# Attention scores: q's high and low parts stacked on the two halves of the partitions, keys on both halves, two score passes for a group of heads instead of three

## The chip, the cores and the metric

One Trainium2 chip, one NeuronCore. The metric is the device time of one execution in microseconds (us). TensorE is called PE in the rows, VectorE DVE, ScalarE ACT, GpSimd POOL; SP issues the DMAs; PEld is TensorE's load of the stationary operand.

## The reference, cut to what matters

One decoder layer in fp32 on x of 2 x 1024 x 256: a Mamba-2 block with its gated MLP, then cross attention on a context of 2 x 77 x 256, then an FFN with int weights, each followed by a layer norm. The change is in the cross attention:

```python
q = (xq @ Wq.T + bq).reshape(B, N, HEADS, HEAD_DIM).transpose(0, 2, 1, 3)   # 16 heads of 16
k = (xk @ Wk.T + bk).reshape(B, M, HEADS, HEAD_DIM).transpose(0, 2, 1, 3)   # M = 77
scores = jnp.einsum('bhnd,bhmd->bhnm', q, k) * scale
weights = jax.nn.softmax(scores, axis=-1)
```

## The kernel before

The 2048 tokens are 16 tiles of 128, four tiles to a block. Each engine has its own program, written out by hand in order; semaphores tie them together.

**Two-part products.** A product in fp32 accuracy is made of fp32r matmuls on a high part (the value rounded) and a low part (the remainder): `split_product` issues high x high, high x low and low x high into one bank. So q, transposed, stands in `qT_high` and `qT_low`: 256 rows as two slabs `m` of 128 partitions. The keys stand in `keys_high` and `keys_low`, per batch and slab a block-diagonal matrix: 128 rows and 8 heads x 77 columns, with zeros (by `head_mask`) in the rows of the other heads, so that one matmul of 128 x 308 gives the scores of a group `g` of four heads.

**Early, the keys.** After its second input block TensorE makes keys and values (`fill_kv`), VectorE adds the bias and masks the keys (`drain_kv`, L1067, four instructions, then two for the values, L1073). SP waits for these, stores the values to memory (L468) and, when stored, loads them back in another layout (L476, L478). GpSimd multiplies them by a mask (L581, `values`) and then sums the convolution's halo (L549, L554), for which VectorE waits at the first instruction of a later convolution (L1103).

**The query stage.** For each block of 512 tokens: TensorE transposes the block (L1654), ScalarE takes its high part (`hT_high`, L775), VectorE the low part (`hT_low`, L1087), TensorE makes q by 12 matmuls (six for each slab, into banks 2 and 3), ScalarE adds the bias into `qT_high` (`add_bias`, L980) and VectorE makes `qT_low` (`add_bias_low`, L1328). TensorE starts a slab of the next block when VectorE has released its bank (`q_low_ready`). VectorE's program has the low parts of block i+1's input ahead of `add_bias_low(i)`.

**The attention.** TensorE's program for tile n: transpose the first two fills of the probabilities of tile n-2 (L1754, eight), `scores(n, 0)`, transpose tile n-3's output (L1788, two), transpose the third fill (L1754, two), `scores(n, 1)`, weigh the values of tile n-2 (L1767, 20 matmuls), project tile n-3 (six matmuls). `scores` is two groups into two banks. VectorE takes the maximum and subtracts it (L1352, L1356), ScalarE makes the exponentials (L1011). ScalarE's program for the tile: copy fills 0 and 1 out of PSUM (`probT`, L1004), copy the transposed output (`attT_high`, L996), copy fill 2 (L1004), two exponentials. `weigh_values` waits for all three copies. After the exponentials of tiles 6 to 9 ScalarE also has a cast of the FFN's weights (L1026, L1029).

```python
            for n in range(TILES + 3):
                if 2 <= n < TILES + 2:
                    drain_probT(n - 2, 0), drain_probT(n - 2, 1)
                if n >= 3:
                    drain_attT(n - 3)
                if 2 <= n < TILES + 2:
                    drain_probT(n - 2, 2)
                if n < TILES:
                    exponentials(n, 0), exponentials(n, 1)
```

Of the kernel before, what the change touches and what calls it, by code (L numbers as in the profile page):

```python
# [21 lines left out]
BATCH, LENGTH, DIM = 2, 1024, 256  # L22
TOKENS = BATCH * LENGTH
# [34 lines left out]
HALF_HEADS = HEADS // 2  # L58
GROUP_HEADS = 4
HALF_ROWS = HALF_HEADS * CTX  # L60
HALF_CHUNKS = -(-HALF_ROWS // P)
# [28 lines left out]
_at = 0  # L90
for _name, _n in [("ident", P), ("upper", P), ("later", P), ("ones", P), ("head_mask", P // HD),
                  ("chunk_mask", ATT_CHUNKS * CHUNK_HEADS), ("carry", BLOCKS)]:
    CON[_name] = slice(_at, _at + _n)
    _at += _n
# [27 lines left out]
def decoder_program(nc, d):  # L122
# [8 lines left out]
    with ctx:  # L131
# [35 lines left out]
        after_mixer = ExitStack()  # L167
        keys_high = [sb(f"keys_high{b}", KD, P // HD, CTX, dtype=f32r, life=after_mixer) for b in range(BATCH)]
        ffn_down_high = sb("ffn_down_high", PAIRS, DIM, dtype=f32r, life=after_mixer)
# [15 lines left out]
        later_high = sb("later_high", P, dtype=f32r)  # L185
        keys = [sb(f"keys{b}", KD, P // HD, CTX, life=split_stage) for b in range(BATCH)]
        split_stage.close()
        keys_low = [sb(f"keys_low{b}", KD, P // HD, CTX, dtype=f32r) for b in range(BATCH)]
        values = [sb(f"values{b}", ATT_CHUNKS, CHUNK_HEADS, VW) for b in range(BATCH)]
# [96 lines left out]
        attention = ExitStack()  # L286
        qT_high = sb("qT_high", KD, TOKENS, dtype=f32r, life=attention)
        qT_low = sb("qT_low", KD, TOKENS, dtype=f32r, life=attention)
        attention.close()
# [88 lines left out]

        query_hT_filled, query_hT_ready, query_hT_split = (sem(f"query_hT_{what}") for what in ("filled", "ready", "split"))
        q_filled, q_high_ready, q_low_ready = sem("q_filled"), sem("q_high_ready"), sem("q_low_ready")  # L380
        wq_high_ready, wq_low_ready = sem("wq_high_ready"), sem("wq_low_ready")
# [46 lines left out]
        def down_bank(p, i, t):  # L428

            return (6, 7, 0, 1)[t] if p is ffn and i == BLOCKS - 1 else 6 + t % 2  # L430

        def per_head(a, n):

            return a.unsqueeze(2).broadcast_to([P, a.shape[1], n])
# [11 lines left out]
        def _(sp):  # L446
# [19 lines left out]
            for b in range(BATCH):  # L466
                sp.wait_ge(kv_drained, BATCH * KD + b + 1)
                sp.dma_start(d["v_rows"][b].rearrange("h m e -> m h e"), v_sb[b][0:CTX]).then_inc(v_stored, 16)  # L468
            sp.wait_ge(v_stored, 16 * BATCH)
            sp.wait_ge(memory_set, 5)  # L470
# [280 lines left out]
        def _(act_e):  # L751
# [207 lines left out]
            for i in range(BLOCKS):  # L959
                mlp_gates(i, 0)  # L960
                if i < BLOCKS - 1:
                    square_hs(i + 1)
                mlp_gates(i, 1), mlp_main(i, 0), mlp_gates(i, 2), mlp_main(i, 1)
                if i == 1:
                    act_e.wait_ge(att_loaded, 32)
                    nc.scalar.copy(wq_high, wq).then_inc(wq_high_ready, 1)
                    nc.scalar.copy(wo_high, wo).then_inc(wo_high_ready, 1)
                if i == BLOCKS - 1:
                    for b in range(BATCH):
                        nc.scalar.copy(keys_high[b], keys[b]).then_inc(keys_high_ready, 1)  # L970
                mlp_gates(i, 3), mlp_main(i, 2)
                if i < BLOCKS - 1:
                    drain_high(mlp.hT_filled, mlp.hT_ready, hT_high[(i + 1) % 2], i + 1)
                mlp_gates(i, 4), mlp_main(i, 3), mlp_gates(i, 5), mlp_main(i, 4), mlp_main(i, 5)


            def add_bias(i):
                for m in range(KD):
                    act_e.wait_ge(q_filled, KD * i + m + 1)
                    nc.scalar.activation(qT_high[:, m, BLOCK * i:BLOCK * (i + 1)], bank(2 + m), ACT.Identity,  # L980
                                         bias=vec[:, VEC["bq"]][:, m:m + 1]).then_inc(q_high_ready, 1)

# [59 lines left out]
        def _(dve):  # L1042
# [17 lines left out]
            def drain_kv():  # L1060
# [3 lines left out]
                for b in range(BATCH):  # L1064
                    for m in range(KD):
                        q = KD * b + m
                        nc.vector.scalar_tensor_tensor(  # L1067
                            keys[b][:, m], per_row(psum[:, q * CTX:(q + 1) * CTX], P // HD), vec[:, VEC["bk"]][:, m:m + 1],
                            per_head(head_mask, CTX), ALU.add, ALU.mult).then_inc(kv_drained, 1)
                dve.wait_ge(memory_set, 5)  # L1070
# [370 lines left out]
        def _(pe):  # L1441
# [65 lines left out]
            def fill_z(i, t):  # L1507
# [6 lines left out]
                if (i, t) == (2, 0):  # L1514
                    pe.wait_ge(kv_drained, BATCH * KD + BATCH)
                for half, (at, columns) in enumerate(((0, HALF_Z + SSM_HEADS), (HALF_Z + SSM_HEADS, HALF_Z))):
# [222 lines left out]
            pe.wait_ge(mlp.summed, TILES)  # L1739
            pe.wait_ge(q_low_ready, KD * BLOCKS)  # L1740
            pe.wait_ge(keys_low_ready, BATCH)
# [30 lines left out]
            def scores(n, half):  # L1772
# [76 lines left out]
def constants():  # L1849
# [7 lines left out]
    con[:, CON["ones"]] = 1.0  # L1857
    con[:, CON["head_mask"]] = row // HD == np.arange(P // HD)[None, :]
    for j in range(ATT_CHUNKS):
# [72 lines left out]
```

## Time and profile before

| | us |
|---|---|
| median of three runs | 608.55 (606.77, 608.55, 608.70) |
| the profiled execution | 606.66, of which its span 604.9 |
| TensorE busy | 533.1 (88% of the span) |
| VectorE, ScalarE, GpSimd busy | 377.6, 265.4, 249.9 |
| mean granted TensorE clock | 0.953 of full speed |

The chain of work that ended last lies on TensorE for 67% of the span, on VectorE for 11%, GpSimd 6%, ScalarE 5%. A share over the whole span says little here: the stages have different limits. In time from the span's start the keys are made at 58 to 65 us, the query stage runs from 343 to 386, the attention from 386 to 487, the FFN from there to the end.

### The profile page before, as it was taken

What the parts mean: (1) busy time and instruction counts of PE and PEld (TensorE: products, weight loads), DVE (VectorE), ACT (ScalarE), POOL (GpSimd) and SP (SyncE); (2) the same over time, 40 slices, a digit from 0 to 9 for tenths busy, and PEclk for the clock granted to TensorE, in tenths of its full rate; (3) what the DMA queues carried; (4) which work ended last, traced back from release to release, by engine and by line L of the source; (5) the groups of instructions that cost most, each with busy time, mean ns of one, the idle gap of its engine ahead of it and who ended that gap; (6) DMA issues with size and microseconds to landing.
All of it is one profiled execution on the core that took longest, in us unless ns stands there. A gap on an engine that the chain in (4) does not pass through costs nothing.

```text
span 604.9 us, 9085 instructions
## 1 busy us (share of the span) xinstructions
PE 533.1 (88%) x3220; PEld 455.8 (75%) x3220; DVE 377.6 (62%) x656; ACT 265.4 (44%) x525; POOL 249.9 (41%) x237
## 2 busy tenths in 40 slices
PE   2989996899999968797999796689999989999994
PEld 1878885677667756686887585589999978988884
DVE  2738747699999997536062407677887635556252
ACT  5777567534444365415041502455655524133140
POOL 1351026999899955618051903000160015243251
PEclk9989998899999998999699978999999989999998
DMA  9000302000000023000000000000000000011011
GB/s 319 16 2 2 23 1 98 0 2 0 0 0 0 0 85 159 0 1 1 1 1 1 0 1 0 1 1 2 2 1 2 1 1 1 1 37 35 1 36 35
DMA packets 11597, 13.08 MB, mean 22 GB/s; under 512 B 5418, under 2 KB 9770, under 8 KB 11306
## 3 DMA queue, kind: packets, MB, share of 16 engines
q1 hardware_dynamic: 11562, 12.62, 6.4%
q8 instruction: 22, 0.36, 0.3%
q14 instruction: 13, 0.11, 0.1%
HBM read 10.35 MB, written 2.26 MB: 21 GB/s over the span
## 4 chain that ended last, share of the span: by engine, by line
PE 67%; DVE 11%; issue 7%; POOL 6%; ACT 5%; DMA 1%; DVEq 1%; ACTq 0%; SPq 0%; POOLq 0%
PE psum L1445 51%; PE psum L1767 5%; POOL act_low L701 3%; PE psum L1640 3%; PE psum L1754 2%; DVE work L1196 1%; PE psum L1486 1%; DVE work L1212 1%; DMA wide<-in_win 1%; POOL keys_low L723 1%; DVE hT_low L1087 1%; DVE work L1168 1%; DVE work L1203 1%; PE psum L1654 1%; DVE work L1192 1%
## 5 line engine op out<-in xcount | busy, mean ns | idle before, releaser
L701 POOL TENSOR_TENSOR act_low<-late,act_high 128x512 fp32r<-128x512 f32 (+1 forms) x48 | 69.4, 1449 | 40.4 <-ACT act_high L942 40.4
L934 ACT ACTIVATE late<-psum 128x512 f32<-128x512 f32 (+1 forms) x48 | 28.7, 598 | 127.5 <-PE psum L1445 127.5
L1256 DVE TENSOR_TENSOR late<-psum,stream 128x256 f32<-128x256 f32 x32 | 13.4, 425 | 76.5 <-PE psum L1445 69.8
L1282 DVE TENSOR_TENSOR late<-late,psum 128x512 f32<-128x512 f32 x44 | 30.0, 685 | 46.1 <-PE psum L1445 38.7
L1112 DVE SCALAR_TENSOR_TENSOR work<-psum,vec,work 128x509 f32<-128x509 f32 (+2 forms) x72 | 48.3, 740 | 0.0
L514 POOL TENSOR_SCALAR block_in_rstd<-cross_mean_var 128x4 f32<-128x4 f32 x4 | 0.8, 193 | 113.9 <-DVE cross_mean_var L1390 113.7
L514 POOL TENSOR_SCALAR block_rstd<-block_mean_var 128x4 f32<-128x4 f32 x8 | 1.6, 194 | 97.4 <-DVE block_mean_var L1265 97.4
L1445 PE MATMUL psum<-mlp_down_high,act_high 128*128 128x256 f32 x96 | 33.7, 352 | 8.1 <-POOL act_low L701 8.1
L1640 PEld LDWEIGHTS psum<-work 128*128 128x128 f32 x256 | 29.8, 191 | 14.0 <-DVE work L1196 12.1
L1445 PE MATMUL psum<-work 128*128 128x512 f32 (+2 forms) x86 | 36.5, 527 | 3.4 <-ACT work L895 2.5
L1445 PE MATMUL psum<-hT_high,ffn_gu_high 128*128 128x512 f32 x96 | 38.6, 402 | 0.5 <-DVE stream L1380 0.5
L1445 PE MATMUL psum<-hT_high,ffn_gu_low 128*128 128x512 f32 x96 | 38.1, 397 | 0.0
L1767 PEld LDWEIGHTS psum<-values,probT 128*128 128x128 f32 (+1 forms) x320 | 37.4, 191 | 0.8 <-ACT probT L1004 0.8
L1445 PE MATMUL psum<-hT_low,ffn_gu_high 128*128 128x512 f32 x96 | 37.9, 395 | 0.0
L1445 PE MATMUL psum<-hT_high,mlp_gu_high 128*128 128x512 f32 x88 | 36.1, 411 | 1.9 <-DVE hT_low L1087 1.9
L1767 PE MATMUL psum<-values,probT 128*128 128x51 f32 (+2 forms) x320 | 37.1, 273 | 0.5 <-ACT probT L1004 0.5
L1011 ACT ACTIVATE prob<-prob 128x616 f32<-128x616 f32 x32 | 23.0, 718 | 32.5 <-DVE prob L1356 32.5
L630 POOL TENSOR_SCALAR_AFFINE_SELECT parts<-work 128x2048 fp32r<-128x2048 f32 x16 | 35.9, 2241 | 2.0
L1445 PE MATMUL psum<-hT_low,mlp_gu_high 128*128 128x512 f32 x88 | 35.2, 400 | 0.0
L1445 PE MATMUL psum<-hT_high,mlp_gu_low 128*128 128x512 f32 x88 | 35.0, 398 | 0.0
L1352 DVE TENSOR_REDUCE late<-psum 128x8 f32<-128x616 f32 x32 | 25.4, 793 | 14.7 <-PE psum L1445 14.7
L942 ACT CAST act_high<-late 128x512 fp32r<-128x512 f32 (+1 forms) x48 | 29.5, 614 | 9.5 <-DVE late L1282 8.1
(218 smaller groups left out, 1639.0 us busy)
## 6 DMA issues: line engine op xcount, KB each, us to landing
stream<-in_x SPq DMA_DIRECT2D x4, 512.0 KB, 7.9
out<-late SPq DMA_DIRECT2D x4, 512.0 KB, 2.9
ffn_gu<-in_ffn_gu SPq DMA_DIRECT2D x1, 1536.0 KB, 7.9
mlp_gu<-in_mlp_gu SPq DMA_DIRECT2D x1, 1408.0 KB, 6.0
wide<-in_win SPq DMA_DIRECT2D x1, 768.0 KB, 5.7
mlp_down<-in_mlp_down SPq DMA_DIRECT2D x1, 768.0 KB, 4.2
ffn_down<-in_ffn_down SPq DMA_DIRECT2D x1, 768.0 KB, 9.3
wide<-in_win SPq DMA_DIRECT2D x1, 520.0 KB, 6.5
```

Of the source, the lines that this page charges most:

```text
L630: nc.gpsimd.affine_select(out=a_upper.rearrange("p a h t -> p (a h) t"), in_=per_head(a_step.rearrange("p a h -> p (a h)"), P), compare_op ...
L701: nc.gpsimd.tensor_tensor(act_low[0:rows, m, :], act[0:rows, m % 2, :], act_high[0:rows, m, :].bitcast(f32), ALU.subtract).then_inc(p.act_ ...
L934: nc.scalar.activation(silu_gate[0:rows, m % 2, :], bank(2 + 2 * (m % 2))[0:rows], ACT.Silu) \
L942: nc.scalar.copy(act_high[0:rows, m, :], act[0:rows, m % 2, :]).then_inc(p.act_high_ready, 1)
L1011: nc.scalar.activation(prob[:, n % 2, heads, :], prob[:, n % 2, heads, :], ACT.Exp, scale=float(HD) ** -0.5) \
L1112: nc.vector.scalar_tensor_tensor(conv[:, m + u, shift:], psum[:, at + 512 * u:at + 512 * u + BLOCK - shift], conv_w[:, conv_place[m + u], ...
L1256: nc.vector.tensor_tensor(summed[:, t, :], bank(down_bank(p, i, t), DIM), stream[:, BLOCK_TILES * i + t, :], ALU.add).then_inc(p.summed, 1)
L1282: nc.vector.tensor_tensor(act[:, m % 2, :], silu_gate[:, m % 2, :], bank(3 + 2 * (m % 2)), ALU.mult) \
L1352: nc.vector.tensor_reduce(top, scores, AX.X, ALU.max).then_inc(max_ready, 1)
L1445: last = nc.tensor.matmul(out, lhsT, rhs, start=k == 0, stop=k == len(pairs) - 1)
L1640: last = nc.tensor.matmul(bank(4)[:, h * HEAD_DIM:(h + 1) * HEAD_DIM], decay[:, h, :], xdt[:, h, :], start=True, stop=True)
L1767: last = nc.tensor.matmul(bank(6)[:, at:at + count * VW], probT[0:rows, j, :], values[b][0:rows, j, 0:count, :].rearrange("p h e -> p (h e)"),
```

## The change

q has one tile, `q_pairs`: for each group `g` of four heads (64 rows of q) one half of the partitions holds the high part and the other half the low part. ScalarE writes the high part to the half where the rows stand in PSUM (`group_rows(g)`), VectorE the low part to the other half. The keys of a group are made on their own half and copied to the other half by four DMAs; `keys_high` and `keys_low` then have each group's keys on both halves. A group's scores are two matmuls, `q_pairs` with `keys_high` and with `keys_low`, over all 128 partitions: high x high + low x high, then high x low + low x low.

```diff
-        qT_high = sb("qT_high", KD, TOKENS, dtype=f32r, life=attention)
-        qT_low = sb("qT_low", KD, TOKENS, dtype=f32r, life=attention)
+        q_pairs = sb("q_pairs", GROUPS, TOKENS, dtype=f32r, life=attention)
...
+        def group_rows(g, other=False):
+            at = GROUP_ROWS * ((g + other) % 2)
+            return slice(at, at + GROUP_ROWS)
...
+            for b in range(BATCH):
+                for g in range(2):
+                    sp.dma_start(keys[b][group_rows(g, other=True), g::2], keys[b][group_rows(g), g::2]) \
+                        .then_inc(keys_paired, 16)
             sp.wait_ge(v_stored, 16 * BATCH)
...
                 if i == BLOCKS - 1:
+                    act_e.wait_ge(keys_paired, 16 * 2 * BATCH)
                     for b in range(BATCH):
                         nc.scalar.copy(keys_high[b], keys[b]).then_inc(keys_high_ready, 1)
...
                     act_e.wait_ge(q_filled, KD * i + m + 1)
-                    nc.scalar.activation(qT_high[:, m, BLOCK * i:BLOCK * (i + 1)], bank(2 + m), ACT.Identity,
-                                         bias=vec[:, VEC["bq"]][:, m:m + 1]).then_inc(q_high_ready, 1)
+                    for g in (2 * m, 2 * m + 1):
+                        rows = group_rows(g)
+                        nc.scalar.activation(q_pairs[rows, g, BLOCK * i:BLOCK * (i + 1)], bank(2 + m)[rows], ACT.Identity,
+                                             bias=vec[rows, VEC["bq"]][:, m:m + 1]).then_inc(q_high_ready, 1)
...
-                    for m in range(KD):
-                        q = KD * b + m
+                    for g in range(GROUPS):
+                        q, rows = KD * b + g // 2, group_rows(g)
...
-                    dve.wait_ge(q_high_ready, KD * i + m + 1)
-                    nc.vector.scalar_tensor_tensor(qT_low[:, m, tokens], bank(2 + m), vec[:, VEC["bq"]][:, m:m + 1],
-                                                   qT_high[:, m, tokens].bitcast(f32), ALU.add, ALU.subtract) \
-                        .then_inc(q_low_ready, 1)
+                    for g in (2 * m, 2 * m + 1):
+                        rows = group_rows(g)
+                        dve.wait_ge(q_high_ready, GROUPS * i + g + 1)
+                        nc.vector.scalar_tensor_tensor(q_pairs[group_rows(g, other=True), g, tokens], bank(2 + m)[rows],
+                                                       vec[rows, VEC["bq"]][:, m:m + 1],
+                                                       q_pairs[rows, g, tokens].bitcast(f32), ALU.add, ALU.subtract) \
+                            .then_inc(q_low_ready, 1)
...
-                    need(pe, q_low_ready, KD * (i - 1) + m + 1)
+                    need(pe, q_low_ready, GROUPS * (i - 1) + 2 * m + 2)
...
-                    at = (g % 2) * GROUP_HEADS
-                    last = split_product(bank(g, GROUP_HEADS * CTX), [(
-                        [q[:, half, tokens] for q in (qT_high, qT_low)],
-                        [k[b][:, half, at:at + GROUP_HEADS, :].rearrange("p h m -> p (h m)") for k in (keys_high, keys_low)])])
+                    last = product(bank(g, GROUP_HEADS * CTX), [
+                        (q_pairs[:, g, tokens], k[b][:, g].rearrange("p h m -> p (h m)")) for k in (keys_high, keys_low)])
```

TensorE's program in a tile of the attention, before, from the transposes of `att` (L1788) over the third fill (L1754) and the second pass of scores to the first matmul on the values:

```order
L1788 MATMUL psum<-con,late 128x128 [waits cross_summed,att_ready]
...
L1754 MATMUL psum<-con,prob 128x128 [waits probT_ready,prob_ready]
...
L1445 MATMUL psum<-keys_high,qT_high 128x308 [waits shifted]
L1445 MATMUL psum<-keys_low,qT_high 128x308
L1445 MATMUL psum<-keys_high,qT_low 128x308
...
L1767 MATMUL psum<-values,probT 128x34 [waits att_ready,probT_ready]
```

The same place after (the dots stand for second rows of the same work, and for the second group's three rows before and two rows here):

```order
L1805 MATMUL psum<-con,late 128x128 [waits cross_summed,att_ready]
...
L1773 MATMUL psum<-con,prob 128x128 [waits probT_ready,prob_ready]
...
L1464 MATMUL psum<-keys_high,q_pairs 128x308 [waits shifted]
L1464 MATMUL psum<-keys_low,q_pairs 128x308
...
L1786 MATMUL psum<-values,probT 128x34 [waits att_ready,probT_ready]
```

A pass of scores has four matmuls where it had six; nothing else on TensorE moved. VectorE's program in the query stage, from the statistics of the last MLP block to the first maximum, before:

```order
L1265 BN_AGGR block_mean_var<-block_stats 128x2 x4
L1087 TENSOR_TENSOR hT_low<-psum,hT_high 128x512 x2
L1328 SCALAR_TENSOR_TENSOR qT_low<-psum,vec,qT_high 128x512 x2
L1273 TENSOR_SCALAR stream<-late,block_mean_var,block_rstd 128x256 x4
...
L1328 SCALAR_TENSOR_TENSOR qT_low<-psum,vec,qT_high 128x512 x4
L1352 TENSOR_REDUCE late<-psum 128x8
```

and after:

```order
L1281 BN_AGGR block_mean_var<-block_stats 128x2 x4
L1103 TENSOR_TENSOR hT_low<-psum,hT_high 128x512 x2
L1346 SCALAR_TENSOR_TENSOR q_pairs<-psum,vec,q_pairs 64x512 x4
L1289 TENSOR_SCALAR stream<-late,block_mean_var,block_rstd 128x256 x4
...
L1346 SCALAR_TENSOR_TENSOR q_pairs<-psum,vec,q_pairs 64x512 x8
L1371 TENSOR_REDUCE late<-psum 128x8
```

(Where three dots stand, two rows of `hT_low` and one block of q's low parts read as above.) Each block has four instructions on 64 partitions where it had two on 128, as many columns each; ScalarE's `add_bias` likewise. On SP's queue the four copies of the keys come behind the stores of the values and ahead of their loads:

```order
L475 DMA v_rows<-work 77x16x17 [waits kv_drained] x2
L478 DMA keys<-keys 64x2x308 x4
L487 DMA work<-v_rows 128x4x17 [waits memory_set,v_stored]
L489 DMA work<-v_rows 104x17
```

Before, the loads (L476) followed the stores (L468) directly.

## Rows read from the trace of the kernel before

**Rows 1.** Busy time of a stretch, middle of the attention: PE, PEld, DVE, ACT, POOL, granted clock, DMA.
```profile
398.30:433.50 35.20, 35.20 (x298) 35.19 (x298) 26.39 (x47) 20.43 (x38) 0.00 (x0) 1.00 0.01 2
```

**Rows 2.** Chain of work that ended last, one tile: start, duration, work.
```profile
404.55 0.87 PE psum L1754 x8
405.43 0.85 PE psum L1445 x6
...
410.50 0.87 PE psum L1754 x8
```

**Rows 3.** Timeline of that tile's second half: start, duration, engine, line, operation.
```profile
406.11 0.38 PE L1788 MATMUL psum<-con,late 128*128 128x128 f32 x2
...
406.53 0.37 ACT L996 CAST attT_high<-psum 128x256 fp32r<-128x256 f32 x1 [0.43 <-PE psum L1788]
...
406.80 0.38 ACT L1004 COPY probT<-psum 128x256 f32<-128x256 f32 x1
...
407.27 1.00 PEld L1767 LDWEIGHTS psum<-values,probT 128*128 128x128 f32 x8
```

**Rows 4.** Timeline behind the last scores, where TensorE waits for the third copy.
```profile
483.74 0.40 ACT L1004 COPY probT<-psum 128x256 f32<-128x256 f32 x1
...
484.19 0.41 PEld L1767 LDWEIGHTS psum<-values,probT 128*128 128x128 f32 x3 [0.79 <-ACT probT L1004]
```

**Rows 5.** Timeline of ScalarE, a cast of the FFN's weights and the copies behind it.
```profile
422.38 1.03 ACT L1026 CAST ffn_gu_high<-ffn_gu 128x1024 fp32r<-128x1024 f32 x1
423.31 1.07 ACT L1004 COPY probT<-psum 128x512 f32<-128x512 f32 x2
```

**Rows 6.** Timeline of PEld, the scores of the attention's second tile.
```profile
389.22 0.19 PEld L1445 LDWEIGHTS psum<-keys_high,qT_high 128*128 128x128 f32 x1 [1.13 <-DVE prob L1356]
```

**Rows 7.** Chain of work that ended last, q's matmuls of two blocks.
```profile
367.74 4.51 PE psum L1445 x12
...
375.43 3.04 PE psum L1445 x12
```

**Rows 8.** Timeline of the query stage, TensorE and VectorE.
```profile
367.74 0.76 PE L1445 MATMUL psum<-hT_high,wq_high 128*128 128x512 f32 x1 [3.01 <-DVE qT_low L1328]
...
374.54 1.40 DVE L1328 SCALAR_TENSOR_TENSOR qT_low<-psum,vec,qT_high 128x512 fp32r<-128x512 f32 x2
...
375.43 0.47 PE L1445 MATMUL psum<-hT_high,wq_high 128*128 128x512 f32 x1 [2.31 <-DVE qT_low L1328]
...
385.46 0.75 DVE L1328 SCALAR_TENSOR_TENSOR qT_low<-psum,vec,qT_high 128x512 fp32r<-128x512 f32 x1 [0.65 <-ACT qT_high L980]
```

**Rows 9.** Groups by shape, count, then busy us and mean ns: ScalarE and VectorE.
```profile
L934 ACT ACTIVATE late<-psum 128x512 f32<-128x512 f32 x9 | 5.4, 598 | 38.8 <-PE psum L1445 38.8
...
L934 ACT ACTIVATE late<-psum 48x512 f32<-48x512 f32 x2 | 1.2, 592 | 3.3 <-PE psum L1445 3.3
...
L1282 DVE TENSOR_TENSOR late<-late,psum 128x512 f32<-128x512 f32 x44 | 30.0, 685 | 46.1 <-PE psum L1445 38.7 <-POOL act_low L701 7.2
...
L1285 DVE TENSOR_TENSOR late<-late,psum 48x512 f32<-48x512 f32 x4 | 2.8, 690 | 4.2 <-ACT late L934 3.7 <-POOL act_low L701 0.6
```

**Rows 10.** Busy time of two stretches of the query stage, columns as in the first group.
```profile
367.70:371.00 3.30, 3.26 (x8) 2.62 (x9) 3.30 (x4) 0.00 (x0) 3.30 (x3) 0.50 0.00 0
375.40:386.40 11.00, 6.96 (x32) 5.29 (x33) 4.64 (x7) 4.57 (x7) 0.00 (x0) 1.00 0.00 0
```

**Rows 11.** Timeline early, VectorE and GpSimd around the keys and the halo.
```profile
60.67 3.16 DVE L1067 SCALAR_TENSOR_TENSOR keys<-psum,vec,con 128x616 f32<-128x616 f32 x4 [1.82 <-PE psum L1445]
...
65.99 0.17 DVE L1100 COPY work<-psum 128x6 f32<-128x6 f32 x1 [1.50 <-ACT work L792]
...
81.70 0.22 POOL L554 TENSOR_TENSOR work<-work 128x18 f32<-128x18 f32 x1
...
89.34 0.17 DVE L1103 TENSOR_TENSOR work<-work 128x6 f32<-128x6 f32 x1 [5.00 <-ACT work L792]
```

**Rows 12.** DMA issues: size, median us to landing.
```profile
ffn_down<-in_ffn_down SPq DMA_DIRECT2D x1, 768.0 KB, 9.3
```

More of the change, by code:

```diff
@@ L59 @@
 GROUP_HEADS = 4
+GROUPS = HEADS // GROUP_HEADS
+GROUP_ROWS = GROUP_HEADS * HD
 HALF_ROWS = HALF_HEADS * CTX
@@ L90 @@
 _at = 0
-for _name, _n in [("ident", P), ("upper", P), ("later", P), ("ones", P), ("head_mask", P // HD),
+for _name, _n in [("ident", P), ("upper", P), ("later", P), ("ones", P), ("head_mask", GROUP_HEADS),
                   ("chunk_mask", ATT_CHUNKS * CHUNK_HEADS), ("carry", BLOCKS)]:
@@ L167, in decoder_program @@
         after_mixer = ExitStack()
-        keys_high = [sb(f"keys_high{b}", KD, P // HD, CTX, dtype=f32r, life=after_mixer) for b in range(BATCH)]
+        keys_high = [sb(f"keys_high{b}", GROUPS, GROUP_HEADS, CTX, dtype=f32r, life=after_mixer) for b in range(BATCH)]
         ffn_down_high = sb("ffn_down_high", PAIRS, DIM, dtype=f32r, life=after_mixer)
@@ L185, in decoder_program @@
         later_high = sb("later_high", P, dtype=f32r)
-        keys = [sb(f"keys{b}", KD, P // HD, CTX, life=split_stage) for b in range(BATCH)]
+        keys = [sb(f"keys{b}", GROUPS, GROUP_HEADS, CTX, life=split_stage) for b in range(BATCH)]
         split_stage.close()
-        keys_low = [sb(f"keys_low{b}", KD, P // HD, CTX, dtype=f32r) for b in range(BATCH)]
+        keys_low = [sb(f"keys_low{b}", GROUPS, GROUP_HEADS, CTX, dtype=f32r) for b in range(BATCH)]
         values = [sb(f"values{b}", ATT_CHUNKS, CHUNK_HEADS, VW) for b in range(BATCH)]
@@ L379, in decoder_program @@
         query_hT_filled, query_hT_ready, query_hT_split = (sem(f"query_hT_{what}") for what in ("filled", "ready", "split"))
+        keys_paired = sem("keys_paired")
         q_filled, q_high_ready, q_low_ready = sem("q_filled"), sem("q_high_ready"), sem("q_low_ready")
@@ L466, in _ @@
             for b in range(BATCH):
-                sp.wait_ge(kv_drained, BATCH * KD + b + 1)
+                sp.wait_ge(kv_drained, BATCH * GROUPS + b + 1)
                 sp.dma_start(d["v_rows"][b].rearrange("h m e -> m h e"), v_sb[b][0:CTX]).then_inc(v_stored, 16)
+            for b in range(BATCH):
+                for g in range(2):
+                    sp.dma_start(keys[b][group_rows(g, other=True), g::2], keys[b][group_rows(g), g::2]) \
+                        .then_inc(keys_paired, 16)
             sp.wait_ge(v_stored, 16 * BATCH)
@@ L1064, in drain_kv @@
                 for b in range(BATCH):
-                    for m in range(KD):
-                        q = KD * b + m
+                    for g in range(GROUPS):
+                        q, rows = KD * b + g // 2, group_rows(g)
+                        shape = [GROUP_ROWS, GROUP_HEADS, CTX]
                         nc.vector.scalar_tensor_tensor(
-                            keys[b][:, m], per_row(psum[:, q * CTX:(q + 1) * CTX], P // HD), vec[:, VEC["bk"]][:, m:m + 1],
-                            per_head(head_mask, CTX), ALU.add, ALU.mult).then_inc(kv_drained, 1)
+                            keys[b][rows, g], psum[rows, q * CTX:(q + 1) * CTX].unsqueeze(1).broadcast_to(shape),
+                            vec[rows, VEC["bk"]][:, g // 2:g // 2 + 1],
+                            head_mask[rows].unsqueeze(2).broadcast_to(shape), ALU.add, ALU.mult).then_inc(kv_drained, 1)
                 dve.wait_ge(memory_set, 5)
@@ L1514, in fill_z @@
                 if (i, t) == (2, 0):
-                    pe.wait_ge(kv_drained, BATCH * KD + BATCH)
+                    pe.wait_ge(kv_drained, BATCH * GROUPS + BATCH)
                 for half, (at, columns) in enumerate(((0, HALF_Z + SSM_HEADS), (HALF_Z + SSM_HEADS, HALF_Z))):
@@ L1739, in _ @@
             pe.wait_ge(mlp.summed, TILES)
-            pe.wait_ge(q_low_ready, KD * BLOCKS)
+            pe.wait_ge(q_low_ready, GROUPS * BLOCKS)
             pe.wait_ge(keys_low_ready, BATCH)
@@ L1857, in constants @@
     con[:, CON["ones"]] = 1.0
-    con[:, CON["head_mask"]] = row // HD == np.arange(P // HD)[None, :]
+    con[:, CON["head_mask"]] = row % GROUP_ROWS // HD == np.arange(GROUP_HEADS)[None, :]
     for j in range(ATT_CHUNKS):
```

## The prediction

> **What bounds the kernel now.** I read the chain of work that ended last first, then the busy times by stage, then the timeline of one tile of the attention and of the query stage, the two stages that the change touches.
>
> In the attention TensorE is the bound: in the middle of it, it is busy for all of 35.20 us at a granted clock of 1.00, with VectorE at 26.39 and ScalarE at 20.43 [rows 1]. The chain runs on TensorE from tile to tile, 410.50 - 404.55 = 5.95 us each, and a pass of scores is six matmuls in 0.85, so 0.14 each [rows 2]. What the reader should see beside it is how close ScalarE follows. Behind the transposes of `att` at 406.11, ScalarE starts the copy of `attT_high` at 406.53 and the third copy of `probT` at 406.80. That copy ends at 407.18, and TensorE loads the first weights of the values, which are that copy, at 407.27 [rows 3]. TensorE isn't recorded as waiting, but it has 0.09 to spare at most.
>
> In the query stage TensorE doesn't set the pace. It stands idle for 3.01 and 2.31 us before the matmuls of a block, and VectorE's `qT_low` ends the wait [rows 8]. The third block reads like the second. So there the loop from TensorE over ScalarE and VectorE back to TensorE is the bound, and an instruction added to VectorE in it is on the path.
>
> **The change, part by part.** Scores. Each pass has four matmuls instead of six: 2 x 0.14 = 0.28 less, twice in a tile.
> The first pass of a tile gives its 0.28 whole, as what TensorE does next (the transposes of `att` and of the third fill) has waits that are long over.
> The second pass doesn't. Nothing in ScalarE's chain became shorter: from the transposes of `att`, 0.42 to the copy of `attT_high`, 0.27 more to the third copy, 0.38 for that copy, together 1.07 [rows 3]. Where TensorE does wait for that copy, it goes on 0.05 after its end (484.14 to 484.19) [rows 4]. So the values can't begin before 1.07 + 0.05 = 1.12 after the transposes, and today they begin 407.27 - 406.11 = 1.16 after. Of the second 0.28, only 0.04 is gained, and the rest turns into a wait of TensorE for ScalarE's third copy. A tile gains 0.28 + 0.04 = 0.32 and takes 5.63.
> Bounds for a tile: 0.28 (nothing in the second pass) and 0.57 (4 x 0.14, no wait at all). I take 0.32, since the order on ScalarE's queue excludes an earlier copy.
> The first three tiles wait for VectorE (TensorE idle 1.13 before the second tile's scores [rows 6]); I count the first pass's 0.28 once for them. Thirteen tiles follow: 13 x 0.32 = 4.2. Four of these stand behind a cast of the FFN's weights. There the copies start only when the cast of 1.03 is through, 423.31 after a start at 422.38 [rows 5], and ScalarE's queue is the bound from the start of the tile, so I take 0.2 for them instead of 0.32, which is 0.5 less. Together 0.28 + 4.2 - 0.5 = 3.9 gained, with bounds of 3.4 (13 x 0.28) and 7.2 (13 x 0.57).
>
> q's parts. Eight instructions of ScalarE and eight of VectorE become sixteen, with half the partitions and all 512 columns. Half the partitions isn't half the time: 48 partitions take 592 ns where 128 take 598 on ScalarE, and 690 where 128 take 685 on VectorE [rows 9]. TensorE's next block needs both instructions of a slab before its first matmul. Two of VectorE take 1.40, one 0.75 [rows 8], so one more comes 0.65 later if it follows as closely as today, and 0.75 later if it begins only when the other has ended. I take 0.70. ScalarE's own extra instruction is hidden, as it is no longer than VectorE's and runs ahead of it. The second slab needs two more by the time that six matmuls have run, 3.04 / 2 = 1.52 [rows 7], and 1.40 fits under that; without that cover it would cost 0.1 a block. This is paid four times, before three blocks and before the first scores, since the last two instructions of the last block end the stage: 4 x 0.70 = 2.8, bounds 2.6 and 3.0. What else is late: VectorE's `down_norm` behind the first block, which has several us until its tiles are transposed.
> The Trainium skill (VectorE: DVE Perf Modes, section "Two Vector instructions with no wait between them") says that an instruction whose input or output starts in another group of 32 partitions than its predecessor's is held until all earlier ones have ended. The new instructions alternate between the two halves, so by that rule the 0.75 would hold and the cost would be 3.0 instead of 2.8. No row of before has two such instructions behind each other.
>
> Keys. Eight instructions of 64 x 308 take the place of four of 128 x 616, which follow each other at 3.16 / 4 = 0.79 [rows 11]. Bounds for one: 0.40 (half the columns) and 0.79. From 0.65 for 512 columns to 0.79 for 616 it is 0.14 per 104, by which 308 take 0.4, and 0.5 if they don't overlap: 0.1 to 0.8 us more in all. VectorE's next instruction has idled 1.50 for ScalarE [rows 11], which covers that; at the upper bound 1.7 would show.
> The four DMAs move 4 x 158 KB ahead of the loads of the values. GpSimd, which waits for these loads, ended the halo's sum at 81.92, and VectorE used it at 89.34, after an idle time that ScalarE ended [rows 11]: 7.4 us of cover. The nearest row, 768 KB in 9.3 [rows 12], gives 7.6 for 631 KB if the loads stood behind the whole of it, so nothing to 0.2; I take nothing. The new wait of ScalarE for the copied keys comes some 270 us after their issue. `keys_high` and `keys_low` keep their sizes: nothing.
>
> The clock. Behind the idle 3.01 us TensorE ran at 0.50 (1.2 GHz) until 371, and behind the 2.31s at 1.00 (2.4 GHz) [rows 8, 10]. At the half clock a block's twelve matmuls took 4.51 instead of 3.04 [rows 7]: a fall costs 1.47. The change makes the gaps of 2.31 into 2.31 + 0.70 = 3.01, as long as the one with the fall. So each may now fall, and I give each even odds, since one row on each side doesn't make a rule.
>
> The sum: -3.9 + 2.8 = -1.1 us. The profiled execution took 606.66 (604.9 of span and 1.76 around it), so 605.6 with its clock, 607.0 with one more fall and 608.5 with two. The median of the runs is 608.55, 1.9 over the profiled execution; about the price of a fall, but no row shows what those runs had. I forecast one fall, 607.0, which is 0.25% under the median: no difference, where 0.3% is about what a measurement of this kernel can tell from none. Its own range is 605.5 to 608.6.
>
> **Rivals.** No wait takes the place of the second pass (faster). For it: TensorE isn't recorded as waiting there now [rows 3]. Against it: 0.09 of slack, and a chain on ScalarE that the change doesn't touch. Then 7.2 is gained: 606.66 - 7.2 + 2.8 + 1.5 = 603.8.
> The halves cost nothing in the query stage (faster), if an instruction on 64 partitions took half the time. Against it stand the four rows of 48 partitions [rows 9]. Then no gap grows and no clock falls: 606.66 - 3.9 = 602.8.
> The clock falls inside the attention (slower). The place: the new wait for the third copy, in every tile, behind passes that keep TensorE less busy. For it: an idle stretch did lower the clock in the query stage [rows 8, 10]. Against it: 1.00 throughout so far [rows 1], and a wait of some 0.2 us is short beside 3.01. The price is about 1.47 for each; it decides from the third fall on, when 1.1 gained has become 3.3 lost. With five there and one in the query stage: 606.66 - 1.1 + 6 x 1.47 = 614.4.
> The Trainium skill (TensorE: Matmul & The Clock Gate, section "A second HAM failure mode: psum-queue depth-cycling") tells of such a case, brief idling between groups of matmuls that makes the clock swing between its levels. The trace of before has no such swing in the attention.
> That fewer matmuls are not issued is excluded by the order of TensorE's program, four to a pass.
>
> **How the numbers follow.** Forecast with its clock variants 0.70: no fall 0.17 (605.6, 0.5% under the median, so faster), one 0.35, two 0.18 (a quarter, a half and a quarter of 0.70). No wait in the second pass 0.09, free halves 0.05, falls inside the attention 0.12, other losses (keys late, all upper bounds) 0.04. Faster by over 0.3%: 0.17 + 0.09 + 0.05 = 0.31. Within 0.3%: 0.53. Slower: 0.16. The range reaches to the faster rivals' bound at 603.2 and to three falls at 610.2 (606.66 - 1.1 + 4.4 = 610.0), and leaves out the attention at a swinging clock.
>
> **What would show it.** Tiles of the attention 5.6 us apart, and TensorE waiting for `probT` ahead of the values with about 0.2 idle: right. Tiles at 5.4 and no such wait: the first rival. Idle times of about 3.7, 3.0 and 3.0 us before the query blocks, and the first scores at 389.2 instead of 386.4 (later by any fall): right. A granted clock of 0.50 in the second or third block is the fall. VectorE's `keys` should end by 65.9. What would make the prediction wrong is a granted clock under 1.00 in the attention, a first use of the halo that GpSimd ends, or a ScalarE that reaches the third copy earlier than 1.07 after the transposes.

## The result, and the profile after

| | before | after |
|---|---|---|
| median of six runs, us | 607.82 | 612.66 |
| ratio, 95% interval | | 1.0081 [1.0058, 1.0104] |
| the profiled execution, us (its span) | 606.66 (604.9) | 613.53 (611.7) |
| mean granted clock | 0.953 | 0.937 |

Slower by 4.84 us, and outside the range of 603.2 to 610.2. The ratios and intervals, here and below, leave out runs in which the chip was in a slower state, and need not be the quotient of the two medians. Set side by side, the chains of the two traces put the 6.8 us between the spans in four places. At the first matmul behind the keys the kernel after is 2.5 us late, and by the query stage 2.9; 2.2 of that was there before the keys, where both kernels issue the same instructions (a load took 7.13 instead of 5.75, and the clock was low over another stretch). The query stage adds 7.4 (the first scores at 396.65 instead of 386.42). The attention gives 3.4 back. Behind it nothing changes.

The attention after, in three views: busy times of a stretch (columns as in [rows 1]), the chain over one tile, and the timeline of the same tile's second half.

```profile
408.40:433.60 25.20, 25.17 (x206) 24.02 (x205) 19.53 (x36) 15.59 (x30) 0.00 (x0) 1.00 0.00 1
```

```profile
411.06 2.37 PE psum L1786 x20
...
416.66 2.37 PE psum L1786 x20
```

```profile
415.91 0.37 ACT L1010 CAST attT_high<-psum 128x256 fp32r<-128x256 f32 x1
...
416.18 0.38 ACT L1018 COPY probT<-psum 128x256 f32<-128x256 f32 x1
...
416.61 2.31 PEld L1786 LDWEIGHTS psum<-values,probT 128*128 128x128 f32 x20 [0.20 <-ACT probT L1018]
```

TensorE stays the bound at full clock. A tile takes 5.60 where it took 5.95 [rows 2], and the wait that the prediction named is there: 0.20 for the third copy of `probT`, against none recorded in [rows 3].

The query stage: TensorE's and VectorE's timeline, the chain's rows of q's matmuls, and busy times of the stretches in which these ran.

```profile
371.50 0.76 PE L1464 MATMUL psum<-hT_high,wq_high 128*128 128x512 f32 x1 [3.92 <-DVE q_pairs L1346]
...
379.63 3.10 DVE L1346 SCALAR_TENSOR_TENSOR q_pairs<-psum,vec,q_pairs 64x512 fp32r<-64x512 f32 x4
...
381.31 0.77 PE L1464 MATMUL psum<-hT_high,wq_high 128*128 128x512 f32 x1 [3.22 <-DVE q_pairs L1346]
...
389.74 0.47 PE L1464 MATMUL psum<-hT_high,wq_high 128*128 128x512 f32 x1 [3.21 <-DVE q_pairs L1346]
```

```profile
371.50 5.46 PE psum L1464 x12
...
379.63 0.74 DVE q_pairs L1346
380.40 0.77 DVE q_pairs L1346
381.31 4.35 PE psum L1464 x12
...
389.74 4.41 PE psum L1464 x12
```

```profile
371.40:376.80 5.40, 5.30 (x13) 4.06 (x14) 3.95 (x6) 0.00 (x0) 2.91 (x3) 0.50 0.00 0
381.30:385.50 4.20, 4.20 (x13) 3.31 (x14) 1.39 (x2) 0.29 (x1) 0.00 (x0) 0.66 0.00 0
389.70:394.20 4.50, 4.41 (x12) 2.89 (x12) 2.92 (x4) 1.70 (x4) 0.00 (x0) 0.65 0.00 0
```

Each idle time grew by 0.9 [rows 8]: VectorE's added instruction starts 0.77 behind the one before, not 0.65, and the first of a block 0.12 later behind `hT_low` than it did. And all three blocks now ran partly or wholly at 1.2 GHz: 5.46, 4.35 and 4.41 for twelve matmuls, against 4.51, 3.04 and 3.04 before [rows 7].

The keys, in the timeline of VectorE and TensorE's load:

```profile
62.83 4.53 DVE L1082 SCALAR_TENSOR_TENSOR keys<-psum,vec,con 64x308 f32<-64x308 f32 x8 [1.79 <-PE psum L1464]
...
68.26 0.19 PEld L1464 LDWEIGHTS psum<-win_high,parts 128*128 128x128 f32 x1 [0.32 <-issue]
...
91.85 0.17 DVE L1119 TENSOR_TENSOR work<-work 128x6 f32<-128x6 f32 x1 [4.99 <-ACT work L803]
```

They took 4.53, not 3.16 [rows 11]. Now TensorE waits 0.32 (it starts 5.43 behind the beginning of `keys`, 0.36 later than before), as its next product needs the bank that VectorE empties of keys and values. The halo is used 7.1 us after GpSimd's sum ends at 84.76, and ScalarE ends the wait: the four DMAs cost nothing.

### The profile page after: what moved, and what is told of

Its sections match the earlier page's. It is cut to its first block, busy times and chain, and to the rows that moved or that the text cites. A ratio compares the mean times of both kernels' runs of the same rounds, so it can differ in the third digit from the quotient of the medians.

```text
span 611.7 us, 8981 instructions
## 1 busy us (share of the span) xinstructions
PE 534.6 (87%) x3156; PEld 451.2 (74%) x3156; DVE 384.3 (63%) x668; ACT 270.8 (44%) x533; POOL 249.7 (41%) x237
## 4 chain that ended last, share of the span: by engine, by line
PE 68%; DVE 11%; POOL 6%; issue 6%; ACT 5%; DMA 1%; DVEq 0%; ACTq 0%; SPq 0%; POOLq 0%
PE psum L1464 50%; PE psum L1786 5%; PE psum L1659 3%; POOL act_low L712 3%; PE psum L1773 2%; DVE work L1212 2%; PE psum L1505 1%; DMA wide<-in_win 1%; POOL keys_low L734 1%; DVE late L1371 1%; DVE hT_low L1103 1%; PE psum L1673 1%; DVE q_pairs L1346 1%; ACT act_high L953 1%; DVE work L1228 1%
## 5 line engine op out<-in xcount | busy, mean ns | idle before, releaser
L1786 PE MATMUL psum<-values,probT 128*128 128x51 f32 (+2 forms) x320 | 38.6, 277 | 0.5 <-ACT probT L1018 0.5
L1659 PE MATMUL psum<-work 128*128 128x64 f32 x256 | 31.6, 276 | 2.1 <-issue 0.9
```

Source lines behind the costliest of these rows:

```text
L1659: last = nc.tensor.matmul(bank(4)[:, h * HEAD_DIM:(h + 1) * HEAD_DIM], decay[:, h, :], xdt[:, h, :], start=True, stop=True)
L1786: last = nc.tensor.matmul(bank(6)[:, at:at + count * VW], probT[0:rows, j, :], values[b][0:rows, j, 0:count, :].rearrange("p h e -> p (h e)"),
```

## The experiments

Theory: the attention gains what the trace shows; the loss is made of more instructions ahead of TensorE in the query stage, of their missing overlap, and of a clock that falls in the longer idle times. Rival: stacked operands, or copies between the halves, are themselves slow. Medians stand against the kernel before in the same comparison; what a kernel changes is said below, where its name stands ahead of what was expected of it. Each kernel has one trace, and its times within a stage are read from that.

| kernel | median, before | ratio, 95% interval |
|---|---|---|
| two_passes | 605.75, 608.95 | 0.9946 [0.9926, 0.9966] |
| halves | 615.72, 608.95 | 1.0111 [1.0081, 1.0142] |
| banks | 604.26, 608.95 | 0.9896 [0.9854, 0.9939] |
| before_banks | 607.46, 608.28 | 0.9970 [0.9941, 1.0000] |
| order | 610.55, 608.28 | 1.0015 [0.9990, 1.0040] |
| banks_order | 600.49, 608.28 | 0.9858 [0.9823, 0.9892] |
| busy | 606.79, 608.28 | 0.9975 [0.9943, 1.0007] |
| early | 605.15, 608.71 | 0.9944 [0.9912, 0.9977] |
| final | 603.29, 608.71 | 0.9919 [0.9896, 0.9943] |
| final_before | 604.05, 608.71 | 0.9925 [0.9898, 0.9952] |
| busy2 | 605.24, 608.22 | 0.9951 [0.9933, 0.9969] |
| before_busy | 604.08, 608.22 | 0.9935 [0.9910, 0.9960] |
| final_busy | 601.59, 608.22 | 0.9861 [0.9825, 0.9898] |
| late_busy | 601.03, 608.22 | 0.9861 [0.9831, 0.9890] |

**One part alone: the passes.**

```diff
-   last = split_product(bank(g, ...), [([qT_high, qT_low], [keys_high, keys_low])])
+   last = product(bank(g, ...), [(qT_high, keys_high), (qT_high, keys_low)])
```

Of `two_passes`:

> The kernel before, with the product of q's low part and the keys' high part left out of the scores (so the scores lack that term); everything else, the query stage and the keys too, as before. Theory A (the loss is made outside the attention): the attention alone gains what the changed kernel's trace shows, 3.4 us, since tiles come 5.61 apart with TensorE waiting 0.20 for the third copy of probT; so about 604.4 against 607.8, and no tile at 5.4. Theory B (stacked operands of 128 full rows are themselves slower than separate ones): two ordinary passes gain more than 3.4, up to 7.2, so 600.6 to 603.

Two tiles of its chain:

```profile
400.48 2.37 PE psum L1767 x20
...
406.08 2.37 PE psum L1767 x20
```

Measured 3.2 less, tiles 5.60 to 5.61 apart, idle times of 3.01, 2.31 and 2.31 as before. So the stacked operands are no slower than these, and theory A stands.

**The other part alone: the halves.**

```diff
-   nc.vector.scalar_tensor_tensor(qT_low[:, m, tokens], bank(2 + m), ...)     # ScalarE's likewise
+   for rows in (slice(0, 64), slice(64, 128)):
+       nc.vector.scalar_tensor_tensor(qT_low[rows, m, tokens], bank(2 + m)[rows], ...)
```

Of `halves`:

> The kernel before, with only the instructions on q's parts cut into two of 64 partitions each, in place (input and output on the same half); three passes, keys as before. Theory A (two instructions behind each other that start in different partition groups don't overlap): VectorE's instructions begin 0.78 apart with a gap of 0.03 between them, the idle times of TensorE ahead of the query blocks are 3.9, 3.2 and 3.2 us, and with clock falls in them the whole is 3.5 to 7.4 us slower, 611 to 615. Theory B (it is the crossing from one half to the other that can't overlap): in place they follow at 0.65, the idle times are 3.7, 3.0 and 3.0, and the whole is 2.6 to 6.2 slower.

**As many instructions, one start.**

```diff
+   nc.vector.scalar_tensor_tensor(spare[0:64], bank(2 + m)[0:64], ...)        # behind each whole one
```

Of `same_start`:

> The kernel before, with a second instruction on VectorE behind six of the eight of q's low parts, which repeats its first 64 partitions into a tile that isn't in use yet; so as many instructions on VectorE as after the change, but all start at partition 0. Theory A (the start decides): they begin 0.65 apart and overlap, and TensorE's idle times ahead of the query blocks are 3.66, 2.96 and 2.96. Theory C (any instruction on 64 partitions costs 0.78): 3.8 to 3.9, 3.1 to 3.2 and 3.1 to 3.2.

The chain of `halves` and then of `same_start`, VectorE ahead of the first query block:

```profile
368.19 0.65 DVE qT_low L1330
...
368.87 0.77 DVE qT_low L1330
...
369.77 5.46 PE psum L1447 x12
...
379.51 4.41 PE psum L1447 x12
...
387.89 4.39 PE psum L1447 x12
```

```profile
366.32 0.66 DVE qT_low L1332
366.98 0.66 DVE prob L1332
```

TensorE's first query block behind them, in `halves` and in `same_start`:

```profile
369.77 0.77 PE L1447 MATMUL psum<-hT_high,wq_high 128*128 128x512 f32 x1 [3.79 <-DVE qT_low L1330]
```

```profile
367.78 0.77 PE L1449 MATMUL psum<-hT_high,wq_high 128*128 128x512 f32 x1 [3.66 <-DVE prob L1332]
```

In place too, an instruction that starts at the other half begins only after the one before has ended; one that starts at the same partition overlaps, whole slab or half. So theory A holds, and B and C fall. Crossing costs a bit more, as then the first of the pair is held behind `hT_low` as well: TensorE's idle times are 3.01 before, 3.66 with `same_start`, 3.79 with `halves`, 3.92 after. `halves` alone was 6.8 slower, with all three blocks at a lower clock; that and the 3.2 of `two_passes` leave 1.3 of the change's 4.84 for the keys, the crossing and the spread. `same_start` ran once, at 616.93, so it has no row in the table and only its trace is used: of its 10.3 over the span of before, some 3.2 is a clock that fell behind the first values (8.42 for the first tile's step, 5.20 before), and 2.4 lies behind the attention.

**Take the wait away: other banks.** TensorE then also waits until VectorE has emptied the MLP's last products out of those banks.

```diff
+   def q_bank(i, m): return 2 + 2 * (i % 2) + m
-   need(pe, q_low_ready, GROUPS * (i - 1) + 2 * m + 2);  split_product(bank(2 + m), ...)
+   need(pe, q_low_ready, GROUPS * (i - 2) + 2 * m + 2);  split_product(bank(q_bank(i, m)), ...)
```

Of `banks`:

> The changed kernel, with q's products of blocks 1 and 3 in two other PSUM banks, so that TensorE waits for q's parts of two blocks before, not of the last one. Theory A (the added instructions cost because TensorE waits for its banks): TensorE's idle times ahead of the blocks fall from 3.92, 3.22 and 3.21 to 2.36, 1.66 and 1.65, as it goes on 0.15 after hT_low; that is 4.7 less, and if short idle times keep the clock at 1.00, 2.7 to 3.6 less beside it: 612.7 - 4.7 - 2.7 = 605.3 or lower. Rival (VectorE's own time is the bound there, whatever the banks): 611 to 612.7.

Of `before_banks`:

> The kernel before, with q's products of blocks 1 and 3 in two other PSUM banks. Theory A: TensorE's idle times ahead of the blocks fall from 3.01, 2.31 and 2.31 to 2.3, 1.6 and 1.6, which gives 2.1 less, and 1.0 to 1.5 more if the first block's clock stays at 1.00: 605.4 to 606.9 against 609. Then the change on top of it is worth what the run with the changed kernel's banks showed, 604.3, so 1 to 3 us. Rival (the banks give the kernel before nothing): 608 to 609.

TensorE's timeline and chain in `banks`:

```profile
367.57 0.48 PE L1468 MATMUL psum<-hT_high,wq_high 128*128 128x512 f32 x1 [2.31 <-issue]
...
374.65 0.47 PE L1468 MATMUL psum<-hT_high,wq_high 128*128 128x512 f32 x1 [1.61 <-issue]
```

```profile
367.57 4.59 PE psum L1468 x12
...
374.65 3.02 PE psum L1468 x12
...
380.15 3.04 PE psum L1468 x12
```

The idle times came out as worked out, the second and third block kept 2.4 GHz, and the loss turned into a gain. The kernel before got less from it than expected (0.8 of 2.1), so with these banks the change is worth 3 to 4 us by the medians. The trace of `before_banks` shows one more loss, in a kernel without the change. The clock fell behind the first values, and the first tile took 8.43 where it takes 5.2 in the trace of before:

```profile
394.52 3.49 PE psum L1772 x20
...
402.95 2.15 PE psum L1772 x20
```

```profile
395.10:401.90 6.80, 6.80 (x34) 6.76 (x33) 2.30 (x5) 2.25 (x5) 0.00 (x0) 0.50 0.00 0
```

Such a step came in kernels of both kinds (`same_start`, `final_before` and below `busy`, `early` and `final`), and what sets it off stays open.

**The order in the attention.**

```diff
-   if n >= 3: drain_attT(n - 3)
    if 2 <= n < TILES + 2: drain_probT(n - 2, 2)
+   if n >= 3: drain_attT(n - 3)                                               # TensorE's transposes likewise
```

Of `order`:

> The changed kernel, with the third fill of probT ahead of the transposed att, in TensorE's transposes and in ScalarE's copies. Theory E (the second pass's gain is held by ScalarE's order): TensorE no longer waits 0.20 for the third copy, the tiles come 5.37 to 5.42 apart instead of 5.61 where nothing else holds them, ten such steps or so, and the whole is 2 to 2.5 us faster than the changed kernel: about 610.3. Rival (VectorE or the later attT takes the wait over): tiles at 5.6, 612 to 613.

Of `banks_order`:

> The changed kernel with both: q's products of blocks 1 and 3 in other banks, and the third fill of probT ahead of att. If the two costs are independent, the gain of the order comes on top of the banks': 604.3 - 2.3 = 602.0. If the clock takes it back: 604 or more.

The chain of `order` over one tile:

```profile
411.17 2.15 PE psum L1786 x20
...
416.55 0.48 PE psum L1786 x5
```

5.38 for a tile, no wait ahead of the values, and 2.1 less than after by the medians of two comparisons: ScalarE's order did hold the second pass. From the first values to the last the traces show only 1.3 less (85.99 and 87.25), as other steps grew, one behind a cast from 5.84 to 6.05. With the other banks (`banks_order`) it has the lowest median here, 1.4% under the kernel before; `final_busy` and `late_busy` below have the same ratio within their intervals.

**The clock.**

```diff
+   nc.tensor.matmul(bank(5), wq_high[:, 0, 0:P], hT_high[...], start=True, stop=True)   # 9, 9, 9, 8 times
```

Of `busy`:

> The changed kernel, with matmuls on TensorE whose result nobody reads, in the program's place of its idle times: 9 of 128x512 behind the transposes of query blocks 1, 2 and 3 and 8 behind the last block's products, 0.24 us each at full clock, so about 2.1 us of each idle time of 3.2 to 3.9 is filled. Theory D (the idle time ahead of a block is what lowers the clock): the three blocks' products take 3.0 to 3.1 each where they took 5.46, 4.35 and 4.41, and the whole is up to 6 us faster than the changed kernel, 606.5 to 610. Rival (the clock falls for another reason, for example at any stage change): the products stay at 4.3 to 5.5 and the whole at 612 to 615, later where the added matmuls run past VectorE's release at the lower clock.

Of `busy2`:

> The changed kernel with matmuls on TensorE that nobody reads, ahead of query blocks 1 to 3 (9 each), behind the last block (8), and in the idle times of the first three tiles of the attention (15 in all). Theory D (idle times lower the clock, and the first tiles are one more place of it): granted clock 1.00 from the second query block to the end of the attention, the step from the first to the second tile 4.8 instead of 8, and a median of 604 to 606, so that 7 to 8 us of the changed kernel's time is the clock, more than the whole loss. Rival (the clock falls there whatever TensorE does): the step is 8 in most runs and the median 607 or more.

Of `before_busy`:

> The kernel before with the same kind of matmuls (9, 7, 7, 5, and 10 in the first tiles). If the sum of the instructions is right (3.3 less in the attention, 3.5 more in the query stage, 0.35 for the keys), then without falls the two kernels are within 1 us of each other, this one perhaps 0.5 faster: 603.5 to 605.5. Rival (the change costs 4 to 5 us beside the clock): this one at 600 to 602, 4 to 5 under busy2.

The chain of `busy2`, and its busy times from the first of these rows to the end of the attention:

```profile
368.71 3.14 PE psum L1464 x12
...
375.94 3.13 PE psum L1464 x12
...
383.17 3.15 PE psum L1464 x12
```

```profile
368.70:483.20 114.50, 108.90 (x804) 98.62 (x804) 90.04 (x159) 65.89 (x118) 14.53 (x8) 1.00 0.00 1
```

In `busy` the second and third block were back at 3.12 and 3.14 (the first took 4.44, and the first tile's step 7.97). In `busy2` the clock stays at 1.00 throughout, and that step takes 4.84. TensorE still goes on only when VectorE has released it, so it is not the waits that went but the slow matmuls. Its median is 7.4 below that of after, and `before_busy` is 4.1 below before, of which the stage explains 5.0 and 1.4 (from the first of these products to the first values); the rest lies outside it, for example 1.6 behind the attention, where the clock fell in the trace of after and not in that of `busy2`. Between the two kernels there are 1.2 us left, less than their intervals can tell from none (the two spans are 602.3 and 602.4): without the falls the change costs little or nothing.

**Scores that start earlier, and the keys in another order.**

```diff
-   pe.wait_ge(q_low_ready, GROUPS * BLOCKS)
+   pe.wait_ge(q_low_ready, GROUPS * (BLOCKS - 1))     # all of them only ahead of transpose_prob(0, 0)
-   add_bias_low(2); add_bias_low(3)
+   add_bias_low(2)                                    # add_bias_low(3) behind score(0, 1)
```

Of `early`:

> The changed kernel with other banks and the other order, and with the first scores waiting only for the first three blocks of q, VectorE's last four low parts behind the first tile's scores. Theory A (the added instructions ahead of the first scores cost only because TensorE and VectorE wait for them there): TensorE's idle time of 3.3 us ahead of the first scores falls below 0.5, VectorE's four instructions fill its own idle time, and the whole is 2 to 3 us under the run with banks and order, 600.5, so 597.5 to 598.5; 1.5 to 3 less still if the clock no longer falls there. Rival (VectorE is the bound in the first tiles, so its four instructions come back there): 600 to 601.

Of `final`:

> As the last one, with two more edits: the keys made in the order of the halves (all groups of the lower half, then of the upper), and keys_low made behind the last MLP block's low parts instead of between them. Theory A for the keys (a change of the half keeps instructions from overlapping): the eight take 0.46 to 0.50 each where the half stays and 0.56 where it changes, together some 4.0 instead of 4.53, and TensorE's wait of 0.32 for them falls to nothing: 0.3 less. For keys_low (5.64 us of GpSimd on the chain of work): 2 to 5.6 less. Together 592 to 596. Rival (the keys aren't what TensorE waited for there, and GpSimd's other work takes the place of keys_low): 597 to 598.5.

Of `final_before`:

> The kernel before with the same edits (other banks, other order, early first scores, keys_low late), so three passes and whole instructions on q's parts. If, with its costs hidden, the change is worth what it saves in the attention, this is 3.5 to 5 us slower than the kernel with the change: tiles at 5.95 (or 5.9 where the order helped) against 5.39. Rival (the change costs elsewhere what it saves, whatever is done): within 1.5 us of it.

Of `final_busy`:

> The kernel with other banks, other order, early scores, sorted keys and late keys_low (603.3), with such matmuls ahead of blocks 1 to 3 (6, 4, 4) and 29 in the first tiles. Theory D: the first tile's step falls from 8.77 to about 4.8, no stretch at half clock between 368 and the end of the attention, and the whole is 4 to 5 us less, 598 to 599, or lower. Rival (VectorE, not the clock, made the step 8.77): 603.

Of `late_busy`:

> As the last one, but without the early scores: VectorE's last four low parts ahead of the first scores as in the changed kernel, with 11 matmuls behind the last block and 15 in the first tiles. Theory A with D: 3.3 us of idle time is back ahead of the first scores, of which the early scores had saved 2 to 3: 600 to 602. If the early scores give nothing: equal to the last one within 1 us.

The chain of `early` around the first two tiles, then its busy times over that stretch:

```profile
383.09 0.82 PE psum L1469 x4
...
396.63 4.11 PE psum L1792 x20
...
405.40 2.62 PE psum L1792 x20
```

```profile
389.20:406.30 17.10, 14.42 (x64) 13.93 (x65) 10.61 (x17) 6.94 (x12) 0.00 (x0) 0.50 0.00 0
```

`early` missed by 7 us. The scores do start 3.1 earlier than in `banks_order` (386.21), but the first values come at the same time, 396.4, as VectorE, the bound there, now does its four parts between the tiles; and the clock stays at half for 17 us, far into the tiles where TensorE is the bound: the first step takes 8.77 instead of 4.75. With matmuls in the idle times it takes 4.73 again (`final_busy`), and the time equals that without early scores (`late_busy`) within 0.6, as does the stretch from the first query block's products to the first values (29.97 and 29.83): the early scores give nothing. But `final_busy` missed its 598 to 599 too. Its query stage, in the chain:

```profile
365.53 3.04 PE psum L1468 x12
...
370.39 2.13 issue
372.52 4.51 PE psum L1468 x12
...
379.52 3.04 PE psum L1468 x12
```

The first block kept its clock, the second lost it behind an idle time of 2.13. From the first block's products to the third's it took 13.99, and 13.86 in `final`, which has no added matmuls and lost its clock in the first block: the fall only moved. `late_busy` reads the same (2.14, 4.53).

`final` with its keys in the order of the halves:

```profile
59.53 3.82 DVE L1085 SCALAR_TENSOR_TENSOR keys<-psum,vec,con 64x308 f32<-64x308 f32 x8 [1.82 <-PE psum L1468]
...
64.60 0.19 PEld L1468 LDWEIGHTS psum<-win_high,parts 128*128 128x128 f32 x1
```

3.82 instead of 4.53, and TensorE's wait is gone. The whole was 603.29, where 592 to 596 was expected. Taking `keys_low` out of GpSimd's way gave less than hoped: the last MLP product begins 1.9 earlier than in `early` (346.32, 348.21), as VectorE's `late` ends the next wait. `final` and `final_before` are 0.8 apart, where 3.5 to 5 was expected; in its profile `final` is 3.6 faster from the first values to the last (88.04, 91.64) and 2.2 later at the first, which leaves 1.4 (the spans are 600.1 and 601.6): most of the 2.2 is VectorE's parts of q. From the first scores to the first values `final` takes 13.34, and 12.73 at full clock (`final_busy`), `final_before` 11.08.

## Why the prediction was wrong

**The attention** (3.9 gained; 5.63 a tile): right in mechanism and size. Tiles of 5.60, the wait of 0.20, shown by `order`. The stage gave 3.4: two steps behind casts took 5.84, and two around the FFN's statistics, 6.63 and 6.00, were no shorter than before.

**The query stage** (2.8, bounds 2.6 and 3.0): mis-sized, and outside its bounds. It is 0.91 + 0.91 + 0.90 and 0.78 ahead of the scores, 3.5 together. That the instructions at alternate halves don't overlap stood in the prediction with the Trainium skill (VectorE: DVE Perf Modes, section "Two Vector instructions with no wait between them"), which the runs bear out with 0.77 against 0.66. I applied it between the two instructions only; the first of them, behind `hT_low`, is held by the same rule, for its output starts at the other half, 0.12 more.

**The keys** (nothing): missed by 0.36. I looked for the cover on VectorE, where there was 1.50, and not at who else waits for its keys: TensorE does. And the eight took 0.57 each, not 0.4 to 0.5.

**The clock** (one fall more, 1.47): the step that failed, and the largest. Even odds for two falls of 1.47 was too mild on two counts. Both blocks fell in the trace of after, and again in `halves`, which has the same idle times within 0.13, and in `order`, which has those of after. And 1.47 isn't the price of a fall but what the first block happened to lose before; after, it ran wholly at half clock and took 5.46, 0.95 more. The sum is 0.95 + 1.31 + 1.37 = 3.6 instead of 1.5, and the transposes behind the first block, at half clock too, took 0.26 more.

With these, -3.4 + 3.5 + 0.36 + 3.6 + 0.26 = 4.3, close to the 4.84 of the medians. Another 1.2 of the miss is no step of the change: the sum starts from the profiled execution, 606.66, and the median before is 607.82 here; counted from there, the forecast would have been 608.2. The rival that named the slower side put the falls into the attention, behind its new wait of 0.2. They didn't come there: the wait is harmless. In the first tiles, where VectorE is the bound, the clock did fall after the change (0.51 from 397.8 to 404.7), but cost nothing: from the first scores to the first values it took 9.52, and 9.47 in `busy2`, where it didn't fall.

Three of the prediction's figures do not follow from its working; the forecast of 607.0 doesn't rest on them. 13 x 0.28 and 13 x 0.57 are 3.6 and 7.4, and the bounds of 3.4 and 7.2 need the 0.28 and the 0.5 named ahead of them. The range's lower end of 603.2 leaves out the rival at 602.8. Three falls give 610.0, not 610.2.

Open: why an idle time of 2.31 lowers the clock ahead of the first block (`banks`: 4.59) and not ahead of the second and third of the kernel before. Ahead of those two blocks, 1.61 kept the clock in every kernel with the other banks, 2.96 lowered it once of two times (`same_start`), 3.09 and more each time; but with added matmuls 2.13 lowered it too, ahead of the second (`final_busy`, `late_busy`), and ahead of the first block 1.82 did in `busy` and not in `busy2`. So the added matmuls show that TensorE's idle times bring the falls about, and the length of one idle time alone doesn't say whether it will. Nor is the loss fixed: in `order`, with the idle times of after, the second and third block took 5.46 each.

## What to carry to other kernels

Ahead of saving matmuls, look at what the new layout adds on the engine that TensorE waits for elsewhere, and move that work out of the wait (a second set of banks) in the same edit: the change that lost 0.8% then gains, and with ScalarE's order 1.4% (0.3% of this the banks alone gave the kernel before). When an edit lengthens an idle time of TensorE, price it as the idle time and the work behind it at half clock, all of it, and not by a past row. For each instruction that becomes later, list every engine that waits on its semaphore, not only its own queue.

## What the runs showed of the hardware

Instructions of ScalarE at alternate halves don't overlap either: two on q's high parts take 1.28 whole in the trace of before (0.58 apart), and 1.39 as halves in that of after (0.71 apart). That the start decides was tested on VectorE alone. A stretch at half clock cost nothing where another engine was the bound (6.9 us of it in the first tiles after the change), 3.2 us where it reached into TensorE's own stretch in `before_banks`, and 4.0 in `early`. Matmuls that nobody reads were worth 6 to 7 us to the changed kernel by the medians, 5.0 of it seen in the trace of `busy2`; in `final_busy` they gave nothing in the query stage.
